# One kernel, two edits: who splits the weights of the mixer and the attention layers, and where the second attention layer's skip products and norm stand

### What does this kernel compute?

```python
def gat_conv(x, edge_index, W, a_src, a_dst, bias, heads, out_ch, concat):
    ...
    xl = (x @ W).reshape(n, heads, out_ch)
    alpha_src = jnp.einsum('nhc,hc->nh', xl, a_src)
    alpha_dst = jnp.einsum('nhc,hc->nh', xl, a_dst)
    e = jax.nn.leaky_relu(alpha_src[src] + alpha_dst[dst], 0.2)
    ...
    alpha = e / (s[dst] + 1e-16)
    msg = xl[src] * alpha[:, :, None]
    out = jax.ops.segment_sum(msg, dst, num_segments=n)
    out = out.reshape(n, heads * out_ch) if concat else out.mean(axis=1)
    return out + bias
...
h = gat_conv(x, edge_index, W1, a_src1, a_dst1, b1, HEADS, HID, True)     # 4 heads of 256
h = layer_norm(h, g1, be1)
h = jax.nn.relu(h)
h = h + (h0 @ Wr1 + br1)
h1 = h
h = gat_conv(h, edge_index, W2, a_src2, a_dst2, b2, 1, OUT_DIM, False)    # 1 head of 768
h = layer_norm(h, g2, be2)
h = h + (h1 @ Wr2 + br2)
...
# the mixer, w_qkv 768x2304 and w_proj 768x768
h = _layernorm(x, ln_in_g, ln_in_b)
q, k, v = jnp.split(h @ w_qkv, 3, axis=-1)
kv = jnp.sum(_l2norm(k) * v, axis=1)
out = _layernorm(_l2norm(q) * kv[:, None, :], ln_out_g, ln_out_b) @ w_proj
...
x = x + attention_layers(xn) + mixer(xn)
x = x + experts(_layernorm(x))
```

### What was edited?

GpSimd's splits of the mixer's and attention layers' units are shared out. ScalarE makes every high half (`unit_hi`). GpSimd makes the low halves of most units (`lows`); VectorE makes those of the mixer's first two, the second layer's last and the three skip units of that layer (`unit_lo`). The first two are made where the first experts end.

In the second attention layer the fifteen skip products (five tiles for each of three units) use two banks, and stand before, between and behind the attention tiles. VectorE takes each output row out of PSUM with its bias (ScalarE did this), and makes the norm and the sums tile by tile.

```diff
...
-            pool.wait_ge(e_used[0], SPLITS[0])
-            split_rest(U_MIX1, 4, 2, UNIT)
-            split_rest(U_XL[0], GHEADS, 2, KD * GCOL)
-            split_rest(U_XL[1], DIM // GCOL, 2, GAT1 // P * GCOL)
+            def lows(first, units):
+                with pool.Fori(0, units // 2) as i:
+                    for c in range(2):
+                        u = Unit(first + c, i, 2)
+                        n = unit_cols(first)
+                        hi, lo = at(W[u.slot], slice(None), slice(0, n))
+                        pool.wait_ge(hi_ready, u.n + 1)
+                        pool.tensor_tensor(lo, raw[u.slot][:, 0:n], f32(hi), ALU.subtract).then_inc(unit_ready, 1)
+
+            lows(U_MIX1 + 2, 6)
+            lows(U_XL[0], 2 * GHEADS)
+            lows(U_XL[1], 2)
...
+                if n == 0:
+                    act.wait_ge(e_used[0], SPLITS[0])
+                    for c in range(2):
+                        unit_hi(U_MIX1 + c)
+
+            def unit_hi(n):
+
+                u = Unit(n)
+                act.wait_ge(raw_ready[u.slot], u.loads)
+                act.wait_ge(unit_used, n - 1)
+                act.activation(W[u.slot][0][:, 0:unit_cols(n)], raw[u.slot][:, 0:unit_cols(n)], ACT.Copy).then_inc(hi_ready, 1)
...
+                unit_hi(U_MIX1 + 2 + 2 * n)
...
+                unit_hi(U_MIX1 + 3 + 2 * n)
+            for c in range(2):
+                unit_hi(U_MIX1 + 6 + c)
...
             transposes_hi(TR_MIX_OUT)
+            unit_hi(U_XL[0])
...
             transposes_hi(TR_XN1)
+            unit_hi(U_XL[0] + 1)
...
-                    if layer == 0:
-                        act.activation(wide[:, t, h * GCOL:(h + 1) * GCOL], ps[:, 6 + g % 2, 0:GCOL], ACT.Copy,
-                                       scale=g_inv[:, g:g + 1]).then_inc(o_used, 1)
-                    else:
-                        act.activation(wide[:, t, 0:DIM].rearrange("p (c n) -> p c n", c=2), ps[:, 6:8, 0:WCOL], ACT.Copy,
-                                       scale=g_inv[:, g:g + 1]).then_inc(o_used, 1)
+                    act.activation(wide[:, t, h * GCOL:(h + 1) * GCOL], ps[:, 6 + g % 2, 0:GCOL], ACT.Copy,
+                                   scale=g_inv[:, g:g + 1]).then_inc(o_used, 1)
...
+                        if u > 0 and t == 0:
+                            unit_hi(U_XL[1] + u + 1)
+                if layer == 1:
+                    unit_hi(U_SKIP[1] + 1)
                 positive_part(0)
+
+                def tile_std(t):
+
+                    act.wait_ge(ln_var, TILES * LN_GAT[1] + t + 1)
+                    act.activation(std[:, t:t + 1], mv[:, t, 1:2], ACT.Sqrt, bias=eps_col[:, :]).then_inc(ln_std, 1)
+
+                if layer == 1:
+                    act.wait_ge(xl_done, seen + heads * units * TILES)
+                    for k, n in enumerate(("be", "br")):
+                        act.dma_start(a_row[k][:, :], a[f"L1_gnn_{n}2"].partition_broadcast(P)).then_inc(late_in[1], 16)
+                    for g in range(FULL):
+                        exponentials(g)
+                        positive_part(g + 1)
+                    unit_hi(U_SKIP[1] + 2)
+                    for g in range(tiles):
+                        weights_hi(g)
+                        if g == 0:
+                            exponentials(FULL)
+                            act.activation(warm[:, LN_GAT[1]:LN_GAT[1] + 1], eps_col[:, :], ACT.Sqrt)
+                        else:
+                            tile_std(g - 1)
+                    tile_std(FULL)
+                    return
...
+                    if t == 1 and h < heads:
+                        unit_hi(U_XL[0] + 2 + h)
...
+                    act.dma_start(a_row[k][:, :], a[f"L1_gnn_{n}1"].partition_broadcast(P)).then_inc(late_in[0], 16)
+                unit_hi(U_SKIP[0] + 2)
+                std_of(LN_GAT[0])
+                unit_hi(U_SKIP[0] + 3)
+                unit_hi(U_XL[1])
+                transposes_hi(TR_H1, GAT1 // P)
+                unit_hi(U_XL[1] + 1)
...
+                if n == 0:
+                    for c in range(2):
+                        unit_lo(U_MIX1 + c)
...
+            def unit_lo(n):
+
+                slot = n % 2
+                hi, lo = at(W[slot], slice(None), slice(0, unit_cols(n)))
+                vec.wait_ge(hi_ready, n + 1)
+                vec.tensor_tensor(lo, raw[slot][:, 0:unit_cols(n)], f32(hi), ALU.subtract).then_inc(unit_ready, 1)
...
+                        if u > 0 and t == 0:
+                            unit_lo(U_XL[1] + u + 1)
...
+                def skip_add(j):
+
+                    c, t = j // TILES, j % TILES
+                    into = X[:, t, c * GCOL:(c + 1) * GCOL]
+                    vec.wait_ge(prod_full, PR_SKIP[1] + j + 1)
+                    if c > 0:
+                        vec.wait_ge(prod_used, PR_SKIP[1] + j - TILES + 1)
+                    vec.tensor_tensor(into, into, ps[:, j % 2, 0:GCOL], ALU.add).then_inc(prod_used, 1)
+
+                def output_row(t):
+
+                    row = wide[:, t, 0:DIM].rearrange("p (c n) -> p c n", c=2)
+                    vec.wait_ge(o_full, seen + t + 1)
+                    vec.wait_ge(inv_ready, seen + t + 1)
+                    vec.scalar_tensor_tensor(row, ps[:, 6:8, 0:WCOL], g_inv[:, t:t + 1], bias_row[0][:, :].rearrange("p (c n) -> p c n", c=2),
+                                             ALU.mult, ALU.add).then_inc(o_used, 1)
+
+                def norm_row(t):
+
+                    vec.wait_ge(o_used, seen + t + 1)
+                    row_stats(wide, t, DIM)
+                    order.step(vec.tensor_tensor(X[:, t, :], X[:, t, :], a_row[0][:, :], ALU.add))
+                    order.wait()
+                    vec.bn_aggr(mv[:, t, :], stats[:, t, :, :]).then_inc(ln_var, 1)
+                    vec.wait_ge(ln_var, TILES * LN_GAT[1] + t + 1)
+                    order.step(vec.scalar_tensor_tensor(wide[:, t, 0:DIM], wide[:, t, 0:DIM], mv[:, t, 0:1], bias_row[1][:, :], ALU.subtract, ALU.mult))
+
+                def add_row(t):
+
+                    vec.wait_ge(ln_std, LN_GAT[1] + t + 1)
+                    order.step(vec.reciprocal(rstd[:, t:t + 1], std[:, t:t + 1]))
+                    order.wait()
+                    vec.wait_ge(prod_used, PR_SKIP[1] + SKIP_FIRST + 1 + t)
+                    order.step(vec.scalar_tensor_tensor(X[:, t, :], wide[:, t, 0:DIM], rstd[:, t:t + 1], X[:, t, :], ALU.mult, ALU.add))
+                    order.wait()
+
+                def residual_stats(t):
+
+                    vec.wait_ge(prod_used, PR_SKIP[1] + SKIPS - TILES + t + 1)
+                    row_stats(X, t)
+
+                if layer == 1:
+                    logits(0)
+                    weights(0)
+                    skip_add(0)
+                    unit_lo(U_SKIP[1] + 1)
+                    logits(1)
+                    skip_add(1)
+                    weights(1)
+                    logits(2)
+                    logits(3)
+                    for j in range(2, SKIP_FIRST):
+                        skip_add(j)
+                    unit_lo(U_SKIP[1] + 2)
+                    vec.wait_ge(late_in[1], 32)
+                    order.step(vec.tensor_tensor(a_row[0][:, :], a_row[0][:, :], a_row[1][:, :], ALU.add))
+                    vec.wait_ge(gat_in[1], 64)
+                    order.wait()
+                    vec.wait_ge(prod_used, PR_SKIP[1] + SKIP_FIRST)
+                    weights_lo(0)
+                    weights(2)
+                    logits(FULL)
+                    skip_add(SKIP_FIRST)
+                    for t in range(TILES):
+                        output_row(t)
+                        if t < FULL:
+                            weights_lo(t + 1)
+                        if t + 3 < TILES:
+                            weights(t + 3)
+                        norm_row(t)
+                        if t > 0:
+                            add_row(t - 1)
+                        if SKIP_FIRST + 1 + t < SKIPS:
+                            skip_add(SKIP_FIRST + 1 + t)
+                        if t >= 3:
+                            residual_stats(t - 3)
+                    residual_stats(2)
+                    for j in range(SKIP_FIRST + 1 + TILES, SKIPS - 1):
+                        skip_add(j)
+                    residual_stats(3)
+                    add_row(FULL)
+                    skip_add(SKIPS - 1)
+                    residual_stats(FULL)
+                    return
...
+                def skip_product(j):
+
+                    c, t = j // TILES, j % TILES
+                    unit = U_SKIP[1] + c
+                    if t == 0:
+                        pe.wait_ge(unit_ready, unit + 1)
+                    if j < 2:
+                        pe.wait_ge(xl_done, seen + units * TILES)
+                    else:
+                        pe.wait_ge(prod_used, PR_SKIP[1] + j - 1)
+                    w = unit_view(unit % 2, kd, GCOL)
+                    for k in range(kd):
```

(61 more changed lines are left out.)

### Where does the old version spend its time?

How to read it: one execution, slowest core, us unless ns; L and a number is a source line. 1 busy time by engine, 2 the same in 40 slices (tenths; PEclk the granted TensorE clock), 3 DMA queues, 4 the chain that set the end, 5 groups by cost and what they waited for, 6 DMA issues and landing times. The chain is left out here.

```text
span 2577.2 us, 33841 instructions
## 1 busy us (share of the span) xinstructions
PE 2220.6 (86%) x13346; PEld 2119.2 (82%) x13346; DVE 1442.5 (56%) x2298; ACT 906.3 (35%) x1229; POOL 606.6 (24%) x284
## 2 busy tenths in 40 slices
PE   4899999999999999999689539587866867999995
PEld 4889999998999999999478539487766855999995
DVE  8433445554654223323678671538874476888885
ACT  1223156665332111111156311114401122677772
POOL 4885500000200534432100225222143001000001
PEclk8899999999999999999789869799987976999997
DMA  3411223333331211110389722010121026999995
GB/s 96 130 25 51 86 92 108 129 108 121 108 107 53 74 37 56 56 37 1 106 269 316 237 74 74 25 53 26 46 90 33 13 75 223 361 347 350 350 338 190
DMA packets 158184, 326.79 MB, mean 127 GB/s; under 512 B 14096, under 2 KB 99296, under 8 KB 158042
## 3 DMA queue, kind: packets, MB, share of 16 engines
q1 hardware_dynamic: 133354, 265.68, 30.2%
q10 hardware_dynamic: 18928, 43.27, 4.7%
q0 software_dynamic: 5760, 15.86, 2.1%
HBM read 278.19 MB, written 46.51 MB: 126 GB/s over the span
## 5 line engine op out<-in xcount | busy, mean ns | idle before, releaser
L580 PE MATMUL banks<-weight_hi,xt_hi 128*128 128x384 f32 (+2 forms) x2208 | 740.8, 336 | 56.7 <-DVE wide_rows L1846 12.7
L583 PE MATMUL banks<-weight_lo,xt_hi 128*128 128x384 f32 (+2 forms) x2208 | 722.8, 327 | 0.0
L584 PE MATMUL banks<-weight_hi,xt_lo 128*128 128x384 f32 (+2 forms) x2208 | 722.3, 327 | 0.0
L580 PEld LDWEIGHTS banks<-weight_hi,xt_hi 128*128 128x128 f32 x2208 | 427.1, 193 | 72.1 <-issue 20.7
L756 POOL TENSOR_TENSOR weight_hi<-weight_raw,zero_col 128x2304 fp32r<-128x2304 f32 (+3 forms) x58 | 198.4, 3421 | 1178.9 <-PE banks L580 590.0
L583 PEld LDWEIGHTS banks<-weight_lo,xt_hi 128*128 128x128 f32 x2208 | 427.1, 193 | 0.6 <-issue 0.6
L584 PEld LDWEIGHTS banks<-weight_hi,xt_lo 128*128 128x128 f32 x2208 | 426.5, 193 | 0.0
L1638 DVE TENSOR_TENSOR weight_lo<-weight_raw,weight_hi 128x2304 fp32r<-128x2304 f32 (+2 forms) x153 | 342.8, 2245 | 88.6 <-ACT weight_hi L1023 88.6
L1023 ACT ACTIVATE weight_hi<-weight_raw 128x2304 fp32r<-128x2304 f32 (+2 forms) x153 | 287.0, 1879 | 71.4 <-PE banks L580 45.9
L758 POOL TENSOR_TENSOR weight_lo<-weight_raw,weight_hi 128x2304 fp32r<-128x2304 f32 (+3 forms) x58 | 254.1, 4381 | 4.6
L2069 PE MATMUL banks<-held_hi,a_rel 128*128 128x384 f32 x550 | 189.1, 344 | 0.3 <-DVE held_lo L1419 0.3
(11 more groups left out here) (370 smaller groups left out, 3898.5 us busy)
## 6 DMA issues: line engine op xcount, KB each, us to landing
weight_raw<-L_ffn_w_in SPq DMA_DIRECT2D x102, 1152.0 KB, 6.4
weight_raw<-L_gnn_W_in SPq DMA_DIRECT2D x32, 1152.0 KB
weight_raw<-L_ffn_W_in SPq DMA_DIRECT2D x17, 1152.0 KB, 7.4
products<-bias_rows SPq DMA_DIRECT2D x80, 192.0 KB, 1.9
slot_in<-slot_rows ACTq DMA_DIRECT2D x34, 384.0 KB, 6.2
slot_out<-bias_rows ACTq DMA_DIRECT2D x34, 384.0 KB, 6.0
weight_raw<-L_ffn_W_in SPq DMA_DIRECT2D x17, 576.0 KB, 6.3
product_back<-products SPq DMA_DIRECT2D x10, 960.0 KB, 4.8
```

The lines of the kernel that those rows point to most:

```text
L580: ins = pe.matmul(dst, s[0], m[0], start=start, stop=False)
L583: pe.matmul(dst, s[0], m[1], start=False, stop=False)
L584: return pe.matmul(dst, s[1], m[0], start=False, stop=stop)
```

### What were the times without the change?

| what | value |
| --- | --- |
| time, median of 3 runs | 2585.4 us (2582.15 to 2585.54) |
| profiled execution, its own time | 2578.95 us |
| its span in the trace | 2577.2 us |
| TensorE (PE) busy | 2220.6 us, 86% |
| VectorE (DVE) busy | 1442.5 us, 56% |
| ScalarE (ACT) busy | 906.3 us, 35% |
| GpSimd (POOL) busy | 606.6 us, 24% |

### What was expected?

It took no single engine as full where the change acts: TensorE and VectorE take turns, and the second layer ends serially. Gains of 23 + 9 + 3 - 3, some 32 us, gave 2552 us, between 2536 and 2570.

### Faster or slower?

The kernel went from 2583.78 us (median of 4 runs) to 2519.7 us (median of 4, 2513.52 to 2522.39).

A forecast was written before the change was run, and what follows sets the result against it.

The forecast's parts named there:

- both sources: Second attention layer's new order, some 23 us saved, and additions ahead of the mixer freed from GpSimd's splitting, 9 us saved.
- mixer and first layer at nothing: Mixer and first attention layer: only 3 us gained in the first layer's norm, against about 3 us of ScalarE costs.
- 3 us of gain for one norm: First attention layer: its norm should gain some 3 us.
- 3 us of cost for ScalarE's added halves and its waits for slots: Before the mixer's norms and the second layer's start: ScalarE's extra halves and stops for slots cost about 3 us.
- a tail of 52.5 us: Second attention layer's serial end: three products and the last sums leave about 13 us of its 52.5 us.
- 16 us by which the first output comes later: Second layer: first attention tile comes about 16 us later, as TensorE must first finish seven products waiting for VectorE's sums.
- The end of the first experts: Ten additions ahead of the mixer: without GpSimd's splitting 9 us saved, after VectorE pays about 5 us for two low halves.
- four additions at 2.2 us: Ahead of the mixer: these and one at 5.7 us would take 1 us each without GpSimd's splitting, saving 9 us.
- partly inside its wait for the gathered rows: Ahead of the mixer: VectorE's two low halves, about 5 us, would fall partly in its wait for gathered rows.

### Why was the prediction wrong?

It forecast 2552 us, a gain of 32; the kernel gained 64, to 2519.7 us. The direction and both sources were right. About half of what the sum lacked lies in the mixer and the first attention layer, where it had put nothing, and most of the rest in the second attention layer, where it had put 23 us and 36 came.

**The main cause.** Two gains that lie in different stretches: 36 us in the second attention layer, by its new order, and 25 us ahead of it, by the new splits, with which GpSimd stops VectorE less often. With the layer's new order alone the kernel took 35 us less, all of it in the layer (187.6 to 151.2 us in the traces); from the first gather of expert rows to the end of the first attention layer it took 448.2 us, as before (448.7). With the new splits alone that part took 419.7 us, 29 less.

**The step that failed: mixer and first layer at nothing.** The prediction set 3 us of gain for one norm against 3 us of cost for ScalarE's added halves and its waits for slots. Measured were gains of 8.2 us in the stretch of the mixer and 6.6 us in that of the first layer. What stands behind them is best read from TensorE's idle time, the length of a stretch less TensorE's busy time: in the two stretches together it was 104.2 us before and 90.1 after, 104.9 with the new order alone and 90.2 with the new splits alone. So the new splits take away 14 us, 12.5 of them in the first layer.

GpSimd stopped VectorE at several small places there, which the profile before shows line by line. In the first layer the twenty small products that build the diagonal took 14.0 us before and 4.3 after (first row before, second after; lines by form). Most took 0.28 us in both; the longest before took 3.5 us.

```profile
L1769 DVE TENSOR_SCALAR bias_rows<-ident,alpha 128x128 f32<-128x128 f32 x20 | 14.0, 762 | 0.1
```

```profile
L1846 DVE TENSOR_SCALAR bias_rows<-ident,alpha 128x128 f32<-128x128 f32 x20 | 4.3, 281 | 0.1
```

TensorE waits for just those (view of waits, before and after: us in total, times, longest):

```profile
PE banks L2275 <- DVE bias_rows L1769: 24.5, 4, 7.3
```

```profile
PE banks L2426 <- DVE bias_rows L1846: 5.2, 3, 2.9
```

With the new order alone this wait was 24.5 us too, and with the new splits alone 5.2. Part of it came back elsewhere: TensorE's waits for transposed low halves rose from 6.9 to 15.2 us. The low halves that stayed with GpSimd still stop VectorE: the twenty products with the edge counts grew from 981 to 1475 ns on average, since four of them, in place of one, took 4.0 to 4.1 us and not 0.82. ScalarE's extra work cost little: in the mixer TensorE waited 1.2 us for its counts, 0.5 before.

In the mixer little of the 8.2 us is shown to be the splits'. TensorE idled 51.7 us there in place of 53.3; the other 6.6 us are its own products, which kept it busy 148.4 us in place of 155.0, at a granted clock of 0.88 instead of 0.84. With the order alone, and the old splits, they took 151.4 us at 0.86. One VectorE instruction on 128x10 numbers, for which TensorE's next products wait, took 3.7 us before and 1.1 after, but it met a low half of GpSimd in both (before, then after):

```profile
1629.00 5.04 POOL L758 TENSOR_TENSOR weight_lo<-weight_raw,weight_hi 128x2304 fp32r<-128x2304 f32 x1
1630.35 3.71 DVE L1707 TENSOR_SCALAR norm_m<-norm 128x10 f32<-128x10 f32 x1 [5.00 <-ACT norm L1097]
```

```profile
1618.54 5.05 POOL L866 TENSOR_TENSOR weight_lo<-weight_raw,weight_hi 128x2304 fp32r<-128x2304 f32 x1 [10.30 <-ACT weight_hi L1100]
1622.49 1.14 DVE L1784 TENSOR_SCALAR norm_m<-norm 128x10 f32<-128x10 f32 x1 [5.70 <-ACT norm L1128]
```

Both times it ended within 0.04 us of GpSimd's instruction. It is shorter after the change because it met the low half later in its course.

**The layer: right mechanism, three terms off.** The sum was a tail of 52.5 us, from the last attention row leaving PSUM to the last sum, that becomes 13, less 16 us by which the first output comes later: 23 us. Measured from the end of that last row, the tail went from 51.6 to 9.6 us, and the delay was 13.2 us. Two terms were missing. The stretch that forms the features took 4.1 us less: a wait of TensorE of 3.1 us for a low half by GpSimd is gone, which was still there with the order alone, and a wait for VectorE fell from 4.8 to 1.7 us, while a new one of 3.3 us on ScalarE's queue came. And the next norm began 3.2 us earlier after the last sum, since the statistics of the earlier tiles no longer stand behind it.

That the overlap is what counts is shown by the kernel with all skip products behind the tiles: it took 24 us more, with a tail of 45.0 us of which TensorE worked 42.5. The trace after agrees: between the first and the last output row TensorE is busy 35.1 of 35.4 us. The overlap paid in a second way that no term named. Of the layer's 36 us, 27.3 are idle time of TensorE that is gone. The other 8.5 are its own products, which kept it busy 129.4 us in place of 138.0, because its granted clock between the first and the last output row was 1.00 in place of 0.85, and 1.00 in the tail in place of 0.93. With the order alone it was busy 128.6 us, at the same 1.00, and with all skip products behind the tiles 134.4 us, at 0.86 in the tiles.

**Why the two parts do not add up in the layer.** Alone they gave 46 and 35 us, together 64. The new splits alone gained 19 us in the layer, since VectorE's chain was on its path there; with the new order TensorE bounds the tiles, and the layer took 151.2 us with the old splits and 151.8 with the new. From the last feature block to the first output row, where VectorE now makes two low halves itself, the layer took 45.7 us with the new splits and 43.5 with the old.

**The end of the first experts: right.** 9 us were forecast, and 10.1 came. The prediction's four additions at 2.2 us were a mean of three at 1.0 and one at 5.7, which leaves its sum as it was. When only the two low halves there were given back to GpSimd, two additions took 4.7 and 5.7 us in place of 1.0, and the stretch grew from 25.7 to 29.8 us. The prediction had VectorE make these halves (5.0 us) partly inside its wait for the gathered rows; that did not come. VectorE idled 5.7 us in the stretch with them and 6.5 without, and its first addition started 8.3 us after the first gather with them and 6.0 without. They pay all the same, since two low halves on GpSimd held the additions up for 8.4 us.

The VectorE instruction that meets a GpSimd split behaves as if it were held, not slowed: it ends 0.81 us after GpSimd's instruction does, 1482.48 + 5.67 = 1488.15 against 1481.71 + 5.63 = 1487.34 us in the kernel before.

```profile
1481.71 5.63 POOL L758 TENSOR_TENSOR weight_lo<-weight_raw,weight_hi 128x2304 fp32r<-128x2304 f32 x1
1482.48 5.67 DVE L1677 SCALAR_TENSOR_TENSOR x_rows<-xt_lo,gate,x_rows 128x768 f32<-128x768 f32 x1
```

The Trainium skill says this in "SBUF — State Buffer", section "Who interferes with whom": a VectorE instruction with two inputs in SBUF contends with a GpSimd instruction that reads SBUF, as one in a mode that uses two ports does, the port pair that they share is an exclusive lock, and the one that does not get it "fully blocks". The traces agree with 3.7 and 5.7 us for an addition of 1.0 us, and with the statistics of one operand, which kept 1.02 us for two beside a running split.

**What stays open.** TensorE's clock in the mixer and the first layer. The first layer took 192.6, 198.0 and 198.2 us in three kernels with the same new splits there, at granted clocks of 0.92, 0.89 and 0.89; its idle time was 38.1 to 38.3 us in all three, against 50.9 before, and only its busy time differed, 154.5 to 160.0 us. So the 6.6 us of that stretch are 12.5 of idle time gone and 5.9 of longer products. Why the clock differs from kernel to kernel, and with it most of the mixer's 8.2 us, was not settled.

### What carries over to other kernels?

Price an engine that works beside VectorE by the VectorE instructions that it stretches, all of them: list the mean of each form against the shortest of the same form, also for tiny ones, and look which wait ends on them. Products that do not depend on a serial chain belong inside it where TensorE waits: here twelve of fifteen fitted between logits and tiles, and a tail of 51.6 us became 9.6. Two gains that remove the same wait do not add: measure each alone, and expect the sum only where their stretches differ. Before a gain in a stretch is put down to an edit, take TensorE's busy time off both lengths: here 6.6 of the mixer's 8.2 us were the same products at another clock.

### What did the runs show of the hardware that was not expected?

A split on GpSimd holds even a tiny VectorE instruction until it ends: one on 128x10 numbers took 3.7 us where it started 1.35 us into a low half of 5.0 us, and 1.1 us where it started 3.95 us into one. It goes the other way too: GpSimd's instructions that issue a gather took 2.1 us, twice, while VectorE made two low halves, and the same two 1.0 us where it made none. VectorE's split of 2304 columns took 2.55 us and GpSimd's 5.4 us; with two of them the stretch at the end of the first experts took 25.7 us when VectorE made them and 29.8 when GpSimd made them beside the additions.
